# A two-layer block with attention in between: its middle stage walked in pairs of tiles, rows normalised by ScalarE, keys placed once for all rows, and the inverse softmax sums widened by ScalarE

## The chip, the cores and the metric

The kernel runs on one core of a Trainium2 chip. The metric is the device time of one execution in microseconds. Three runs of the kernel before gave 343.91, 344.03 and 345.38; the median is 344.03.

## The reference, cut to what matters

All tensors are fp32; 1024 tokens of width 256.

```python
x = x + 0.5 * ffn(layernorm(x))      # routed mixture: 8 experts, top 2, inner width 176, plus a shared one of 352
x = x + attention(layernorm(x))      # 16 heads in 4 key groups, head width 16, window of 128 tokens, bias bo
x = x + 0.5 * ffn(layernorm(x))

def attention(x):
    Q = (x @ Wq).reshape(B, T, 4, 4, 16); K = (x @ Wk).reshape(B, T, 4, 16); V = (x @ Wv).reshape(B, T, 4, 16)
    scores = einsum('btgqd,bsgd->bgqts', Q, K) / sqrt(16.)
    scores = where((j <= i) & (i - j < 128), scores, -1e30)
    p = softmax(scores, axis=-1)
    return einsum('bgqts,bsgd->btgqd', p, V).reshape(B, T, 256) @ Wo + bo
```

## The kernel before

The 1024 tokens are 8 tiles of 128 rows, or 4 pairs, or 2 halves. Nearly every product is made with operands split into a high part (fp32r, written by ScalarE) and a low part (the rest, written by VectorE), so that a product of two split operands is three matmuls (`product`, L937). Each engine has its own program, in the order of the code; semaphores join them. The program has three parts: ffn(0), attention, ffn(1). No planner sets the order: it is written out by hand, engine by engine.

**End of ffn(0).** The products of the experts are scattered to `y_dram`; SP reads them back as `yab`, four pairs, and VectorE's `combine(0, b)` adds each pair into `x` (L1496). Meanwhile TensorE runs `keep_clock(FILL)`, 76 matmuls of zeros into a bank that nobody reads.

**The middle stage** makes the inputs of attention. VectorE: after two pairs are combined, statistics of a half (`bn`, `variance`), the inverse deviation with ScalarE (`inv_std`, L672 and L674, then `inverses`, L1286 to L1289), and `rows` (L1294), which writes the normalised rows `xa`. TensorE transposes them (`prep`, L917), ScalarE copies the high part `xh` (L679), VectorE subtracts for the low part `xl` (L1319). TensorE then makes, for each half, the keys (bank 4), the values of four tiles (L1111, bank 7) and four queries (banks 5 and 6). ScalarE splits keys (L822) and scales each query bank twice (L828 into `pcur`, L830 into `prob`, which are free until attention begins); VectorE joins the two to `qs` (L1614). ScalarE and GpSimd make the split values and value differences `vc`, `vdc` (L836, L839, L624 to L629). GpSimd adds the output bias to `x` (L635), eight tiles in a row.

**Transport by SP.** [...] `place_keys(h)` moves a half of `kh` and `kl` into `keys` by 8 DMAs (L449); `tile_keys` copies a window of 256 keys for each tile into a ring `kring` by 2 DMAs (L458), in two planes whose other rows are zero; `tile_queries` fills `qring` by 8 DMAs a tile (L466), and `tile_values` by 2 (L472).

**Attention** runs over 32 units, one for each tile and group; four units are a tile. A unit u: TensorE `scores` (L1142, L1144); VectorE `pick_max` (L1589, L1592); ScalarE four exponentials with sums (L850); TensorE `turn` (L1154, one step of the loop later); ScalarE `probs_high` (L867) and VectorE `probs_low` (L1634); GpSimd the masked copies `pcur` (L644); TensorE the values (L1168, L1176). Once in four units: VectorE inverts the sums (`invert`, L1643) and spreads them to 512 columns (`widen`, L1649, in unit 4t+5), TensorE turns them (`turn_sums`, L1182, in step 4t+6), ScalarE copies them (`inverse_sums`, L875, ahead of that unit's `probs_high`), VectorE multiplies (`normalise`, L1664), ScalarE and GpSimd split the heads (L881, L653), TensorE projects them (`project`, 12 matmuls of L937) and VectorE adds them to `x` (L1669). In the last units the statistics and rows of the next layer norm are already made, in pairs; `highs_pair(0)` (L687) stands inside unit 28, behind its exponentials.

Of the kernel before, what the change touches and what calls it, by code (L numbers as in the profile page):

```python
# [14 lines left out]
P = 128  # L15
T = 1024
TT = T // P
H = 256
# [34 lines left out]
FILL = 76  # L53
# [19 lines left out]
def macaron_kernel(nc, x_in, w_blocks, w_small, row_kind, router_bias, out_bias, out):  # L73
    with ExitStack() as ctx:
# [27 lines left out]

        xa = sb("xa", [P, TT, ROW])
# [28 lines left out]
        nt = sb("nt", [P, 2, TT])  # L132
        maskb = sb("maskb", [P, TT, E], BF16)
# [30 lines left out]
        with ExitStack() as attn_stack:  # L164
# [5 lines left out]
            keys = sb("keys", [P, 2, T], F32R, attn_stack)  # L170
# [3 lines left out]

            kring = sb("kring", [P, 2, 2, 2, 2 * P], F32R, attn_stack)
# [44 lines left out]
        s_xn = sem("s_xn")  # L220
        s_xt = sem("s_xt")
# [58 lines left out]
        s_tkeys = [sem(f"s_tkeys{k}") for k in range(2)]  # L280
# [37 lines left out]
        def down_bank(t, b):  # L318

            return bank[((0, 1), (7, 1))[t][b]]  # L320

# [66 lines left out]
        def _(sp):  # L388
# [52 lines left out]
            def place_keys(h):  # L441
# [3 lines left out]
                for d in range(2):  # L445
                    for c in range(2):
                        for g in range(2):
                            to, fr = 2 * GR * g + GR * d, 2 * GR * c + GR * g
                            sp.dma_start(keys[to:to + GR, c, cs].bitcast(F32), (kh, kl)[d][fr:fr + GR, cs].bitcast(F32))\  # L449
                              .then_inc(s_keys[h], 16)  # L450


            def tile_keys(i, k):
                alone = isinstance(i, int) and i == 0
                w = slice(0, P) if alone else bass.ds(i * P - P, 2 * P)
                for g in range(2):
                    rows = slice(2 * GR * g, 2 * GR * (g + 1))
                    sp.dma_start(kring[rows, k, :, g, (P if alone else 0):2 * P].bitcast(F32), keys[rows, :, w].bitcast(F32))\  # L458
                      .then_inc(s_tkeys[k], 16)

            def tile_queries(i, k):
                for c in range(2):
# [19 lines left out]
            sp.wait_ge(s_keys[0], 8 * 16)  # L482
            for i in range(2):
                tile_keys(i, i)
# [5 lines left out]
            tile_queries(1, 1)  # L490
            tile_values(1, 1)
            place_keys(1)
            sp.wait_ge(s_keys[1], 8 * 16)
            for i in range(2, TT):
                k = i % 2
                sp.wait_ge(s_qs, 2 * QG)
                sp.wait_ge(s_qk, 4 * i - 4)
                tile_keys(i, k)
                tile_queries(i, k)
                sp.wait_ge(s_vcl, 4)  # L500
# [3 lines left out]
            for k in range(2):  # L504
                sp.wait_ge(s_tkeys[k], 2 * 16 * PAIRS)
# [14 lines left out]
        def _(pool):  # L520
# [96 lines left out]
            for g in range(2):  # L617
                other = slice(2 * GR * (1 - g), 2 * GR * (2 - g))
                pool.memset(kring[other, :, :, g, :].bitcast(F32), 0.0).then_inc(s_krz, 1)
                pool.wait_ge(s_krz, g + 1)  # L620
            for h in range(2):
# [1154 lines left out]
```

## Time and profile before

| | us |
|---|---|
| median of three runs | 344.03 |
| the profiled execution, whole | 347.45 |
| its span, first to last instruction | 345.7 |
| expert products of ffn(0) end, filler begins | 103.94 |
| first `combine` | 111.42 |
| first product of the middle stage | 122.83 |
| first score (unit 0) | 143.16 |
| first score of tile 2 (unit 8) | 164.16 |
| DVE / PE / ACT / POOL busy, share of the span | 78 / 88 / 57 / 51 % |

Times of the trace count from the start of the span. Names are PE for TensorE, PEld for its weight loads, DVE for VectorE, ACT for ScalarE, POOL for GpSimd, SPq for the queue from which SyncE issues DMAs. PEclk is the share of the full 2.4 GHz that TensorE's clock was granted.

### The profile page before, as it was taken

To read this page: it belongs to the slowest core of one execution; us is meant where nothing else is said; L and a number is where in the kernel's file an instruction comes from. 1 tells how busy PE (TensorE), PEld (TensorE's weight loads), DVE (VectorE), ACT (ScalarE), POOL (GpSimd) and SP (SyncE) were. 2 spreads that over 40 slices of the span, in tenths; PEclk is the share of its full clock that TensorE was granted. 3 is DMA by queue.
4 is the path that set the end of the run, shared out by engine and by line. 5 is a ranking of instruction groups with operands and counts; after the bars stand their busy time and mean duration, and the time that the engine had idled before them with its cause. 6 is when DMAs were issued, how large, how long until landed. Compare 5 with 4: busy or idle time off the path is not lost.

```text
span 345.7 us, 6969 instructions
## 1 busy us (share of the span) xinstructions
PE 302.9 (88%) x1886; PEld 250.7 (73%) x1891; DVE 270.7 (78%) x740; ACT 198.1 (57%) x606; POOL 176.8 (51%) x251
## 2 busy tenths in 40 slices
PE   7898998899999999797999998599899989999900
PEld 2676977799984567586877886477688879999800
DVE  3888997865667988679898999799878868666646
ACT  2456854567651045779889886774465445566500
POOL 7227733666672053665666465434077317666720
PEclk9898999999999999969999999999999999999975
DMA  6959556243314203443444343730023542423145
GB/s 213 290 146 275 192 163 202 67 125 110 87 69 157 114 2 91 107 94 97 114 114 108 75 99 68 218 119 2 1 92 109 173 126 67 145 86 94 63 179 214
DMA packets 53045, 42.03 MB, mean 122 GB/s; under 512 B 14347, under 2 KB 47887, under 8 KB 52880
## 3 DMA queue, kind: packets, MB, share of 16 engines
q1 hardware_dynamic: 49264, 33.12, 34.2%
q0 software_dynamic: 3744, 8.47, 6.6%
q8 instruction: 17, 0.28, 0.4%
q14 instruction: 20, 0.16, 0.1%
HBM read 21.54 MB, written 13.60 MB: 102 GB/s over the span
## 4 chain that ended last, share of the span: by engine, by line
PE 36%; DVE 25%; DMA 12%; issue 9%; POOL 9%; ACT 6%; SPq 1%; POOLq 0%; DVEq 0%; ACTq 0%
PE psum L937 17%; PE psum L1047 6%; POOL y_dram L586 4%; DMA y_dram<-y,yi 4%; ACT prob L850 4%; POOL xg_dram L568 3%; DVE psum L1589 3%; DMA xg<-xg_dram 3%; DVE nmax L1592 3%; PE psum L1040 2%; DMA yab<-y_dram 2%; PE psum L1168 2%; DVE pall L1634 2%; DMA x<-x_in 2%; POOL yi L580 1%
## 5 line engine op out<-in xcount | busy, mean ns | idle before, releaser
L586 POOL DMA_INDIRECT y_dram<-y,yi x46 | 48.7, 1058 | 37.6 <-ACT y L746 18.2
L644 POOL TENSOR_SCALAR_AFFINE_SELECT pcur<-pall 128x512 fp32r<-128x512 f32 x64 | 42.0, 658 | 39.1 <-ACT pall L867 24.9
L850 ACT ACTIVATE prob<-psum,nmax 128x128 f32<-128x128 f32 x128 | 45.3, 366 | 12.6 <-DVE nmax L1592 12.3
L568 POOL DMA_INDIRECT xg_dram<-xa,idx x32 | 33.5, 1047 | 31.9 <-DVE idx L1397 22.7
L1040 PE MATMUL psum<-dnw,uh 128*128 x184 | 38.7, 303 | 0.7 <-DVE uh L1490 0.7
L1047 PE MATMUL psum<-zeros 128*128 128x512 bf16 x146 | 36.1, 400 | 1.8 <-POOL zeros L522 1.5
L937 PE MATMUL psum<-guh,th 128*128 x92 | 33.6, 366 | 2.9 <-DVE tl L1473 2.9
L732 ACT ACTIVATE sg<-psum 128x176 f32<-128x176 f32 x46 | 14.6, 318 | 29.2 <-PE psum L937 29.2
L937 PE MATMUL psum<-gul,th 128*128 x92 | 29.8, 324 | 0.0
L937 PE MATMUL psum<-guh,tl 128*128 x92 | 29.8, 324 | 0.0
L1040 PEld LDWEIGHTS psum<-dnw,uh 128*128 128x128 f32 x184 | 28.1, 189 | 1.7 <-issue 1.5
L1047 PEld LDWEIGHTS psum<-zeros 128*128 128x128 bf16 x151 | 14.9, 101 | 18.7 <-issue 3.0
L1473 DVE TENSOR_TENSOR tl<-psum,th 128x256 fp32r<-128x256 f32 x46 | 19.4, 423 | 11.4 <-ACT th L725 11.0
L1481 DVE TENSOR_TENSOR hr<-psum,sg 128x128 f32<-128x128 f32 x46 | 13.3, 289 | 18.4 <-ACT sg L732 18.4
L580 POOL TENSOR_SCALAR yi<-xg,rowp 128x1 int32<-128x1 f32 x46 | 20.3, 442 | 14.2 <-DMA xg<-xg_dram 11.9
L1168 PE MATMUL psum<-pall,vprev 128*128 128x512 f32 x64 | 23.6, 451 | 3.8 <-DVE pall L1634 2.2
L850 ACT ACTIVATION_READ_ACCUMULATOR prob<-psum,nmax 128x1 f32 x128 | 26.0, 203 | 0.0
L1589 DVE COPY_PREDICATED psum<-sel_q,psum 128x512 f32<-128x512 int32 x32 | 22.0, 688 | 3.7 <-PE psum L1144 2.4
L746 ACT ACTIVATE y<-psum 128x256 f32<-128x256 f32 x46 | 17.7, 384 | 11.5 <-PE psum L1040 10.8
L725 ACT ACTIVATE th<-psum 128x256 fp32r<-128x256 f32 x46 | 17.5, 380 | 11.5 <-PE psum L1005 11.5
L1592 DVE TENSOR_REDUCE nmax<-psum 128x4 f32<-128x512 f32 x32 | 22.1, 691 | 1.1
L1634 DVE TENSOR_TENSOR pall<-psum,pall 128x512 fp32r<-128x512 f32 x32 | 21.9, 684 | 1.4 <-ACT pall L867 1.2
(255 smaller groups left out, 909.8 us busy)
## 6 DMA issues: line engine op xcount, KB each, us to landing
xg<-xg_dram SPq DMA_DIRECT2D x46, 130.0 KB, 2.2
graw<-w_blocks SPq DMA_DIRECT2D x22, 256.0 KB, 4.5
yab<-y_dram SPq DMA_DIRECT2D x8, 512.0 KB, 5.1
qring<-qs SPq DMA_DIRECT2D x64, 64.0 KB, 2.0
xg_dram<-padrow SPq DMA_DIRECT2D x17, 130.0 KB, 2.7
kring<-keys SPq DMA_DIRECT2D x14, 128.0 KB, 2.3
wsm<-w_small SPq DMA_DIRECT2D x1, 1216.0 KB, 6.9
sraw<-w_blocks SPq DMA_DIRECT2D x3, 384.0 KB, 6.0
```

What stands on the lines that cost most here:

```text
L568: pool.indirect_dma_start(xg_dram, bass.IndirectOffsetOnAxis(ap=idx[:, a, t:t + 1].bitcast(U32), axis=0), xa[:, t, :], None, bounds_check= ...
L580: pool.tensor_scalar(yi[:, s:s + 1], xg[:, s % XG, C_S0:C_S0 + 1], rowp[:, f, s:s + 1], xg[:, s % XG, C_ID:C_ID + 1], ALU.is_equal, ALU.ad ...
L586: pool.indirect_dma_start(y_dram, bass.IndirectOffsetOnAxis(ap=yi[:, s:s + 1].bitcast(U32), axis=0), y[:, s % YR, :], None, bounds_check=T ...
L644: pool.affine_select(out=pcur[:, s, w, :].rearrange("p (h q) -> p h q", h=QG), in_=pall[:, s, w, :].rearrange("p (h q) -> p h q", h=QG), c ...
L850: i = act.activation(prob[:, s, h * P:(h + 1) * P], bank[2 * s + h // 2][:, lo:lo + P], ACT.Exp, bias=nmax[:, s, h:h + 1], accum_out=psums ...
L937: i = pe.matmul(dst, left[a][c], right[b][c], start=first and c == 0 and n == 0, stop=c == chunks - 1 and n == 2, skip_group_check=not first)
L1040: i = pe.matmul(bank[s % 2][:, 0:H], row, dnw[:, bass.ds(e, 1), c, w, :].rearrange("p a n -> p (a n)"), start=n == 0, stop=n == 4)
L1047: pe.matmul(at, zeros[:, 0:P], zeros[:], start=True, stop=True)
L1168: pe.matmul(bank[6], vprev[:, r, cs], pall[:, s, w, :], start=o, stop=False, skip_group_check=True)
L1589: dve.copy_predicated(v[:, :, 0, :], sel_q[:].unsqueeze(1).to_broadcast([P, QG, P]).bitcast(I32), v[:, :, 1, :])\
L1592: dve.tensor_reduce(nmax[:, s, :], v[:, :, 0, :], AX_X, ALU.max, negate=True).then_inc(s_nm, 1)
L1634: dve.tensor_tensor(pall[:, s, 1, :], bank[4 + 3 * s], pall[:, s, 0, :].bitcast(F32), ALU.subtract).then_inc(s_pal, 1)
```

## The change

1. **Pairs.** VectorE makes statistics, inverses and a shift `nm = -mean * rs` for a pair of tiles as soon as the pair is combined. ScalarE writes the rows of all eight tiles of the middle stage, `xa = rs * x + nm`; VectorE's `rows` stays for the last layer norm. TensorE's products go by pairs where they can (values of a pair before the keys), the transposes of the last two pairs stand between the queries, `FILL` is 68 and the filler behind the transposes is 5 matmuls for 8.
2. **Queries.** The last four queries are split into the room of `xa` (`xaq` is the same memory), so that `pcur` and `prob` are free for the first units. Query 7 is made by TensorE in step 2 of attention, split by ScalarE in unit 1; VectorE joins queries 5 and 6 after unit 1 and query 7 after unit 5.
3. **Keys.** `keys` has the two planes with zeroed rows for all 1024 columns; `kring` and its 16 DMAs are gone, and the scores read a window of `keys`. GpSimd's two zeroing memsets are twice as long.
4. **Transport.** The second `place_keys` stands between the two halves of tile 1's query DMAs; from tile 2 on, SP waits for the second half of queries and values only at tile 4.
5. **GpSimd** adds the output bias to four tiles before the first low parts of the values, and to four after the last.
6. **Widening.** `widen` is an ACTIVATE in unit 4t+4 behind `probs_high`; `invert` moves up to unit 4t+4; `inverse_sums` stands behind `probs_high`. `highs_pair(0)` stands before unit 28.

```diff
-FILL = 76
+FILL = 68
+            xaq = sb("xaq", [P, TT, ROW], F32R, raw_stack)
-            keys = sb("keys", [P, 2, T], F32R, attn_stack)
+            keys = sb("keys", [P, 2, 2, T], F32R, attn_stack)
-            kring = sb("kring", [P, 2, 2, 2, 2 * P], F32R, attn_stack)
...
             tile_values(0, 0)
-            tile_queries(1, 1)
+            tile_queries(1, 1, range(1))
+            place_keys(1)
+            tile_queries(1, 1, range(1, 2))
             tile_values(1, 1)
-            place_keys(1)
-            sp.wait_ge(s_keys[1], 8 * 16)
...
+            def normalise_pair(b):
+                act.wait_ge(s_shift, b + 1)
+                for t in (2 * b, 2 * b + 1):
+                    i = act.activation(xa[:, t, 0:H], x[:, t, :], ACT.Identity, scale=rs[:, t:t + 1], bias=nm[:, t:t + 1])
+                i.then_inc(s_xn, 1)
...
+                if u == 1:
+                    queries_high(7)
+                if u:
+                    probs_high(u - 1, 1 - s, u < 3)
+                if u % 4 == 0 and t >= 0:
+                    widen(t)
                 if u % 4 == 1 and t >= 0:
                     inverse_sums(t)
-                if pair is not None:
-                    highs_pair(pair)
-                if u:
-                    probs_high(u - 1, 1 - s, u < 3)
...
+            def widen(i):
+                if i:
+                    act.wait_ge(s_rt, i)
+                act.wait_ge(s_rd, i + 1)
+                act.activation(rexp[:], rsums[:].rearrange("p g h -> p h g").unsqueeze(3).to_broadcast([P, QG, KV, GR]),
+                               ACT.Copy).then_inc(s_rexp, 1)
...
-                unit(u, 0 if u == UNITS - 4 else None)
+                unit(u)
+                if u == UNITS - 5:
+                    highs_pair(0)
...
+            mid_values(0)
+            mid_keys(0)
+            mid_queries(0)
+            mid_queries(1)
+            mid_values(1)
+            prep(1, 1, slice(0, 1))
+            mid_queries(2)
+            prep(1, 1, slice(1, 2))
+            mid_queries(3)
+            mid_values(2)
+            pe.wait_ge(s_xl, PAIRS + 4)
+            mid_queries(4)
+            mid_values(3)
+            mid_keys(1)
+            mid_queries(5)
+            mid_queries(6)
...
             combine(0, 0)
+            mid_bn(0)
             combine(0, 1)
-            dve.wait_ge(s_fin, 2)
-            bn(half_tiles(0))
-            variance(half_tiles(0))
-            norm_half(1, 0)
+            mid_bn(1)
+            mid_shift(0)
+            mid_shift(1)
             combine(0, 2)
             lows(1, 0)
+            mid_bn(2)
             combine(0, 3)
+            mid_shift(2)
+            mid_bn(3)
...
-                if u % 4 == 1 and t >= 0:
-                    invert_sums(t, t % 2)
                 if u >= 2:
                     probs_low(u - 2, u % 2)
+                if u % 4 == 0 and t >= 0:
+                    invert(t, t % 2)
```

How instructions move. ScalarE at the start of the middle stage, before (`lnv` and `rs` are the inverse deviation, `kh` the keys, `pcur` and `prob` the two scalings of a query):

```order
L672 ACTIVATE lnv<-ve 128x4
L674 ACTIVATE rs<-lnv 128x4
L679 ACTIVATE xh<-psum 128x2x256 x2
L672 ACTIVATE lnv<-ve 128x4
L674 ACTIVATE rs<-lnv 128x4
L822 ACTIVATE kh<-psum 128x512
L828 ACTIVATE pcur<-psum 128x512
L830 ACTIVATE prob<-psum,kinds 128x512
L828 ACTIVATE pcur<-psum 128x512
L830 ACTIVATE prob<-psum,kinds 128x512
L679 ACTIVATE xh<-psum 128x2x256 x2
```

and the same place of the changed kernel, behind the inverse deviations of the first two pairs:

```order
L684 ACTIVATE xa<-x,nm,rs 128x256 x4
L690 ACTIVATE xh<-psum 128x2x256 x2
L677 ACTIVATE lnv<-ve 128x2
L679 ACTIVATE rs<-lnv 128x2
L831 ACTIVATE kh<-psum 128x512
L839 ACTIVATE pcur<-psum 128x512
L840 ACTIVATE prob<-psum,kinds 128x512
L684 ACTIVATE xa<-x,nm,rs 128x256 x2
L677 ACTIVATE lnv<-ve 128x2
L679 ACTIVATE rs<-lnv 128x2
L839 ACTIVATE pcur<-psum 128x512
L840 ACTIVATE prob<-psum,kinds 128x512
```

Eight ACTIVATEs that write rows stand between the copies, and the second half's high parts now come one pair at a time, behind a query each. SP at the start of attention, before:

```order
L449 DMA keys<-kh 32x512 x4
L449 DMA keys<-kl 32x512 x4
L458 DMA kring<-keys 64x2x128 x2
L458 DMA kring<-keys 64x2x256 x2
L466 DMA qring<-qs 32x4x128 x8
L472 DMA vprev<-vc 128x4x32
L472 DMA vdiff<-vdc 128x4x32
L466 DMA qring<-qs 32x4x128 x8
L472 DMA vprev<-vc 128x4x32
L472 DMA vdiff<-vdc 128x4x32
L449 DMA keys<-kh 32x512 x4
L449 DMA keys<-kl 32x512 x4
```

and now:

```order
L458 DMA keys<-kh 32x512 x4
L458 DMA keys<-kl 32x512 x4
L467 DMA qring<-qs 32x4x128 x8
L473 DMA vprev<-vc 128x4x32
L473 DMA vdiff<-vdc 128x4x32
L467 DMA qring<-qs 32x4x128 x4
L458 DMA keys<-kh 32x512 x4
L458 DMA keys<-kl 32x512 x4
L467 DMA qring<-qs 32x4x128 x4
L473 DMA vprev<-vc 128x4x32
L473 DMA vdiff<-vdc 128x4x32
```

The copies into `kring` are gone, and the second half of the keys stands ahead of half of tile 1's queries. VectorE once in a tile of attention, before:

```order
L1589 COPY_PREDICATED psum<-sel_q,psum 128x4x128
L1592 TENSOR_REDUCE nmax<-psum 128x4
L1643 RECIPROCAL rsums<-psums 128x16
L1649 COPY rexp<-rsums 128x512
L1634 TENSOR_TENSOR pall<-psum,pall 128x512
```

and now, one unit earlier in the tile:

```order
L1723 TENSOR_TENSOR pall<-psum,pall 128x512
L1730 RECIPROCAL rsums<-psums 128x16
L1681 COPY_PREDICATED psum<-sel_q,psum 128x4x128
L1684 TENSOR_REDUCE nmax<-psum 128x4
L1723 TENSOR_TENSOR pall<-psum,pall 128x512
```

The reciprocal stands behind the low part of the previous unit but one, and the copy to 512 columns is no longer on VectorE.

## Rows read from the trace of the kernel before

**Rows 1.** Busy time of each engine (PE, PEld, DVE, ACT, POOL) by stretch: middle stage

```profile
121.00:134.00 13.00, 12.00 (x64) 8.76 (x61) 11.49 (x30) 7.07 (x16) 6.66 (x8) 1.00 0.16 37
```

**Rows 2.** Timeline, end of ffn(0) to first product: start, duration, instruction

```profile
103.94 16.35 PE L1047 MATMUL psum<-zeros 128*128 128x512 bf16 x74
...
111.42 3.50 DVE L1496 SCALAR_TENSOR_TENSOR x<-yab,wts,x 128x256 f32<-128x256 f32 x8 [1.61 <-DMA yab<-y_dram]
...
117.48 0.16 DVE L1286 SCALAR_TENSOR_TENSOR nt<-ve,rs 128x4 f32<-128x4 f32 x1 [0.51 <-ACT rs L674]
...
118.08 1.38 DVE L1294 TENSOR_SCALAR xa<-x,mv,rs 128x256 f32<-128x256 f32 x4
...
120.13 1.04 PE L917 MATMUL psum<-ident,xa 128*128 128x128 f32 x8
...
122.83 0.47 PE L937 MATMUL psum<-xh,ah 128*128 128x512 f32 x1
```

**Rows 3.** Timeline of DVE, statistics of one pair, late in attention

```profile
216.70 0.74 DVE L1266 BATCH_NORM_STATS2 bst<-x 128x6 f32<-128x256 f32 x2
...
217.84 0.69 DVE L1589 COPY_PREDICATED psum<-sel_q,psum 128x512 f32<-128x512 int32 x1
```

**Rows 4.** ACT by line, 120 to 145: count, busy us, mean ns, idle before

```profile
L830 ACT ACTIVATE prob<-psum,kinds 128x512 f32<-128x512 f32 x8 | 5.5, 684 | 0.0
L828 ACT ACTIVATE pcur<-psum 128x512 fp32r<-128x512 f32 x8 | 4.8, 599 | 3.5 <-PE psum L937 3.4
...
L836 ACT ACTIVATE vc<-vf 128x256 fp32r<-128x256 f32 x2 | 0.8, 413 | 0.0
```

**Rows 5.** Chain that ended last, second half's products: start, us, what

```profile
135.82 1.74 PE psum L1111 x16
137.56 5.75 PE psum L937 x24
```

**Rows 6.** Timeline of SP's queue at the start of attention

```profile
137.64 5.21 SPq L466 DMA_DIRECT2D qring<-qs  x8
...
151.03 3.19 SPq L449 DMA_DIRECT2D keys<-kh  x4
...
160.06 5.19 SPq L466 DMA_DIRECT2D qring<-qs  x8
```

**Rows 7.** DMA issues of the page: count, KB each, us to landing

```profile
qring<-qs SPq DMA_DIRECT2D x64, 64.0 KB, 2.0
```

**Rows 8.** Timeline of PE: first score, first score of tile 2, next unit

```profile
143.16 0.23 PE L1141 MATMUL psum<-negs 128*128 128x128 bf16 x1
...
164.16 0.71 PE L1144 MATMUL psum<-kring,qring 128*128 128x256 f32 x4 [1.10 <-issue]
...
166.08 0.64 PE L1144 MATMUL psum<-kring,qring 128*128 128x256 f32 x4
```

**Rows 9.** Busy time by stretch, first units; PEclk is the seventh figure

```profile
144.00:148.00 4.00, 1.75 (x17) 1.61 (x16) 3.66 (x5) 2.11 (x10) 4.00 (x6) 0.96 0.47 99
148.00:155.00 7.00, 6.69 (x31) 5.91 (x31) 4.66 (x7) 5.47 (x26) 4.96 (x8) 0.53 0.42 92
```

**Rows 10.** Chain that ended last, projections of two tiles running

```profile
181.29 1.41 PE psum L937 x12
...
192.13 1.41 PE psum L937 x12
```

**Rows 11.** By line, 165 to 215, five tiles

```profile
L850 ACT ACTIVATE prob<-psum,nmax 128x128 f32<-128x128 f32 x72 | 25.5, 366 | 4.9 <-DVE nmax L1592 4.9
...
L1649 DVE COPY rexp<-rsums 128x512 f32<-128x512 f32 x5 | 3.5, 697 | 0.9 <-DVE rsums L1643 0.5
...
L1182 PEld LDWEIGHTS psum<-ident,rexp 128*128 128x128 f32 x20 | 2.1, 140 | 2.1 <-DVE rexp L1649 2.1
```

**Rows 12.** Timeline of PE and DVE, units 28 to 31

```profile
223.59 0.69 DVE L1312 TENSOR_TENSOR xl<-psum,xh 128x512 fp32r<-128x512 f32 x1 [1.52 <-ACT xh L687]
...
236.73 0.85 DVE L1649 COPY rexp<-rsums 128x512 f32<-128x512 f32 x1
```

More of the change, by code:

```diff
@@ L320, in down_bank, with query_parts @@
             return bank[((0, 1), (7, 1))[t][b]]
+        def query_parts(n, high, low):
+            if n < QG:
+                return [v[:, n % 2, :].rearrange("p (a n) -> p a n", a=2) for v in (qh, qb)]
+            return [v[:, at + 2 * (n % 2):at + 2 * (n % 2) + 2, 0:H] for v, at in ((high, 0), (low, 4))]
         def head_parts(i):
@@ L448, in place_keys, with tile_queries @@
                             to, fr = 2 * GR * g + GR * d, 2 * GR * c + GR * g
-                            sp.dma_start(keys[to:to + GR, c, cs].bitcast(F32), (kh, kl)[d][fr:fr + GR, cs].bitcast(F32))\
+                            sp.dma_start(keys[to:to + GR, c, g, cs].bitcast(F32), (kh, kl)[d][fr:fr + GR, cs].bitcast(F32))\
                               .then_inc(s_keys[h], 16)
[L453 to L462, printed above, removed]
+            def tile_queries(i, k, part=range(2)):
+                for c in part:
                     for d in range(2):
@@ L840, in unit, with queries_high @@
-            def unit(u, pair=None):
+            def queries_high(n):
+                high, low = query_parts(n, xaq, xa)
+                from_bank = bank[5 + n % 2].rearrange("p (a n) -> p a n", a=2)
+                act.wait_ge(s_qp, n + 1)
+                if n >= 2:
+                    act.wait_ge(s_qs, n - 1)
+                act.activation(high, from_bank, ACT.Copy, scale=QK_SCALE).then_inc(s_qh, 1)
+                act.activation(low, from_bank, ACT.Copy, scale=kinds[:, 0:1]).then_inc(s_qb, 1)
@@ new lines, in _ @@
+            mid_inv_std(1)
+            normalise_pair(0)
+            normalise_pair(1)
+            highs(1, 0)
+            mid_inv_std(2)
+            keys_high(0)
+            queries_high(0)
+            normalise_pair(2)
+            mid_inv_std(3)
+            queries_high(1)
+            normalise_pair(3)
+            highs(1, 1, slice(0, 1))
+            queries_high(2)
+            highs(1, 1, slice(1, 2))
+            queries_high(3)
+            queries_high(4)
+            values_high(0)
@@ L842, in unit @@
+            differences_high(0)
+            keys_high(1)
+            queries_high(5)
+            values_high(1)
+            queries_high(6)
+            differences_high(1)
+            def unit(u):
                 s, t = u % 2, u // 4 - 1
@@ L1691, in _ @@
                 step(u, 0 if u == UNITS - 4 else None)
+                if u == 1:
+                    queries(5)
+                    queries(6)
+                if u == 5:
+                    queries(7)
                 if u in (UNITS - 6, UNITS - 1):
```

207 lines of the change are left out of this document (102 added, 105 removed).

## The prediction

> **What bounds the kernel now.** I read the chain that ended last first, then busy time by stretch, then the timeline of each engine through the middle stage and two tiles of attention, and the groups of instructions by line for single prices. The reader is to see three things.
>
> From the first combine at 111.42 to the first product at 122.83 VectorE works almost alone: combine, statistics, inverse, rows. TensorE's 74 recorded fillers run 16.35 us from 103.94 and end just before the transposes at 120.13 [rows 2]. In the stretch that follows VectorE is busy 11.49 of 13 us, ScalarE 7.07 [rows 1]: there is room on ScalarE.
>
> From 135.82 on TensorE is the chain, 16 value matmuls in 1.74 us and 24 product matmuls in 5.75 [rows 5], up to the first score at 143.16. Then SP sets the pace: it issues the first tile's queries at 137.64 (8 in 5.21 us), the second half of the keys at 151.03, tile 2's queries at 160.06 [rows 6], and unit 8 starts at 164.16 [rows 8]. TensorE idles before that: busy 1.75 of 4 us from 144, and from 148 to 155 the granted clock is 0.53, so mostly the 1.2 GHz level [rows 9].
>
> From there a tile takes about 10.8 us (projection at 181.29, the next at 192.13) [rows 10]. What TensorE waits for once a tile is the widened sums, 2.1 us over five tiles, which VectorE makes between two units' maxima; ScalarE is idle 4.9 us for `nmax` [rows 11].
>
> **The change part by part.** I carry the trace's own times through the new order, engine by engine. Everything up to 111.42 is as before: no wait of VectorE hangs on the filler.
>
> *Rows by pairs.* Combine of a pair costs 3.50 / 2 = 1.75 us [rows 2]; statistics of a pair, from the first instruction to the one behind them, 217.84 - 216.70 = 1.14 [rows 3]; three inverse steps 118.08 - 117.48 = 0.6 [rows 2], plus 0.15 for the new shift, 0.75. So the shifts of pairs 0 and 1 are ready at 111.42 + 1.75 + 1.14 + 1.75 + 1.14 + 0.75 = 117.95 and at 118.7. A row of ScalarE is not in the trace. A copy of 128x256 from SBUF costs 413 ns; a scale taken from a column costs 684 - 599 = 85 ns more [rows 4], and the row has two such columns: 413 + 170 = 583 ns. Bounds: 413, were the columns free, and 684, the 128x512 copy with one column. I take 583, as the sum is of like parts, and 1.1 us a pair, because neighbours overlap a little. Rows are then ready at 119.1 and 120.2 (before: four in 1.38 us from 118.08 on VectorE). The filler is 68 / 76 of 16.35 = 14.6 us and ends near 118.6, out of the way. Transposes, copies (0.5 each) and low parts (0.65 each) give pair 0 at 121.4 and pair 1 at 122.05; five fillers end at 121.8, and the first values start there: 1.0 us earlier than 122.83.
>
> *A rule against it.* The Trainium skill, page ScalarE: Activation LUTs, section Rules for kernel authors, gives adding and multiplying to VectorE, which it calls up to about three times faster. By that rule the eight rows would be lost time: 0.58 against 1.38 / 4 = 0.35 us each, some 0.9 us for the four rows that stand on the path. The trace decides otherwise, as VectorE is the busy engine there [rows 1].
>
> *Products.* TensorE: a product of six matmuls 5.75 / 4 = 1.44, eight value matmuls 1.74 / 2 = 0.87 [rows 5]. Values, keys and query 0 end at 121.8 + 0.87 + 1.44 + 1.44 = 125.55. From there ScalarE is the chain, in its order: query (0.6 + 0.6) 1.2, rows 1.1, inverse deviation 0.45, query 1.2, rows 1.1, high part 0.5, query 1.2, high part 0.5, together 7.25; with one low part of 0.65 on VectorE TensorE can start query 4 at 133.45. Query 4, values, keys, queries 5 and 6 are 4 x 1.44 + 0.87 = 6.63: unit 0 can start at 140.1. VectorE joins queries 2 and 3 behind the low part, about 0.75 each, at 134.95; four of the first tile's eight DMAs are issued in 2.6 us and land 2.0 later [rows 6, 7], 139.55, just in front. First score 140.1 for 143.16: 3.1 us.
>
> *Transport.* SP from 134.95: first tile 5.25, its values 1.35, half a tile 2.6, keys 5.6 (the first four took 3.19, and four queries' DMAs take 2.6 [rows 6], between which the rest should lie), the other half 2.6 (issued by 152.4, landed at 154.4), values 1.35, so that tile 2's queries begin at 153.8 for 160.06, 6.2 earlier. That the ring's copies go saves 1.3 us of SP's queue a tile and the wait for the keys to land before them. What is queued behind the keys is the second half of tile 1: units 6 and 7 wait for it until 154.4. At full clock a unit takes 166.08 - 164.16 = 1.92 us [rows 8], and units 0 to 5 with query 7 between them end near 152, so this costs some 2 us that were not there; it is inside the 6.2. Unit 8 is then at 158.0 if the clock holds, and near 160 if TensorE again runs 7 us at 0.53, which lost it 6.69 / 2 = 3.3 us of work [rows 9], part of it under the waits for DMAs. TensorE is still only half busy there (three units' scores, query 7), so I take 159.0: 5.2 us earlier than 164.16. Bounds 4 and 6.2. GpSimd's longer zeroing (about 2 us more) and its bias adds end before their readers need them; if not, the values of tile 0 come up to 1 us late, under the same DMA waits.
>
> *Widening.* VectorE loses 697 ns a tile, and TensorE its wait of 2.1 / 5 = 0.4 us [rows 11]; ScalarE gets a copy of 128x512, 0.6 us as L828 [rows 4], and had 4.9 / 5 = 1.0 us idle a tile [rows 11]. The nearest bound above is 0.7 us a tile; below, 0.3 us lost, if the copy falls in front of exponentials that were ready. What is late next is the projection, 1.41 us of TensorE [rows 10], or ScalarE. I take 0.5 us for five tiles: 2.5.
>
> *High part before unit 28.* VectorE idled 1.52 us for it [rows 12]; now it stands in front of the exponentials: 1.4. *Last widening*, 0.85 us on VectorE in front of the last low part [rows 12]: 0.4, half of it, since logits hide the rest.
>
> Sum: 5.2 + 2.5 + 1.4 + 0.4 = 9.5 us. The profiled execution took 347.45, so 338.0 in its terms; it lies 3.4 above the median of 344.03, and I cannot place that difference in a stage, so the terms are carried over as differences: **344.0 - 9.5 = 334.5**. Later parts shift as a whole: the weights of ffn(1) are loaded by SP behind the last tile and come earlier by as much.
>
> **The rivals.**
>
> *ScalarE becomes the bound of a tile.* For it: it gets 0.6 us a tile, and its exponentials are already the chain between `nmax` and the turned probabilities. Against: 1.0 us idle a tile [rows 11]. Then the 2.5 become a loss of 0.5 to 1, and half of the 1.4 stays: 5.2 - 0.7 + 0.7 + 0.2 = 5.4 less, 338.6; range 337.5 to 341.
>
> *The first units give the start back.* If the second half of tile 1's queries, behind eight key DMAs, comes later than worked out (each of the sixteen issues ahead may stretch), and the clock falls too, unit 8 starts 2 us earlier and not 5; with half of the rest, 2 + 2 = 4 at most, 340 to 343.
>
> *Slower: the clock.* With unit 0 earlier and its followers bound to DMAs, TensorE is busy under half of the time from 140 to 148, as it was before the clock fell to 0.53 [rows 9]. If there it falls and stays low into the tiles, whose units TensorE fills, each of these costs 1.92 us more [rows 8]. The 9.5 are eaten after five such units beyond those the kernel before also had; with seven it is 344.0 - 9.5 + 13.4 = 348. Against: from 155 on the clock was full again, and the units after it kept TensorE busy. The Trainium skill, page TensorE: Matmul & The Clock Gate, section HAM oscillation, says the same of kernels with recurring waits for DMAs: each idle stretch lowers the clock again.
>
> *Better.* No low clock at all and 0.7 us in every tile: 6.2 + 3.5 + 1.5 + 0.8 = 12, 332 or a little under.
>
> **How the numbers follow.** As worked out 0.65 (its own range 331.5 to 337.5), ScalarE the bound 0.18, start given back 0.07, slower 0.06, better 0.04. The range 330.5 to 341 takes in the first two, the better case and a little of the third, about 0.88. A run of this kernel tells 0.5% (1.7 us) from no change: faster than 342.3 are the first, second and fifth cases and nearly half of the third, 0.90; within it 0.04; slower 0.06.
>
> **What would show it.** First values near 1 us, unit 0 near 3 us and unit 8 near 5 us earlier than in the rows; units 6 and 7 behind the second half of tile 1's query DMAs; projections 10.3 apart and no wait of PE for `rexp`; VectorE not idle for `xh` at unit 28. Wrong would be a first score no earlier than 142, projections still 10.8 apart with ScalarE never idle, or a granted clock of 0.5 behind unit 8.

## The result and the profile after

The changed kernel took 341.16 us (median of 20 runs, 337.47 to 343.61) against 344.22 of the kernel before beside it (20 runs): a ratio of 0.9883, 95% interval 0.9861 to 0.9904, or 4.0 us less by the ratio. The ratio is of the runs within 1.5% of each kernel's fastest; the two medians of all 20 runs are 3.1 us apart. The forecast was 334.5, 9.5 us less, with a range that ended at 341.0: right in its sign, 5.5 us short in its size.

| profiled execution | before | after |
|---|---|---|
| span | 345.7 | 339.4 |
| mean granted clock | 0.960 | 0.962 |
| first combine | 111.42 | 108.91 |
| from it: first score / unit 8 / unit 31 / end | 31.74 / 52.74 / 119.23 / 234.28 | 28.11 / 48.52 / 116.37 / 230.49 |
| a tile: (unit 23 - unit 11) / 3 | 10.46 | 10.66 |

What lies before the first combine is not touched by the change, and its 2.5 us are scatter: two kernels with the old middle stage (experiments 4 and 5) had it at 108.87 and 109.51. The prediction could not place the 3.4 us by which its profile lay above the median; most of them lie here. From 10 to 30 us the mean granted clock was 0.83 in this profile of before, 0.91 in that of after. All places below are counted from the first combine.

The timeline of after by the same places as [rows 2, 8] (start, duration, instruction):

```profile
108.91 1.80 DVE L1573 SCALAR_TENSOR_TENSOR x<-yab,wts,x 128x256 f32<-128x256 f32 x4 [1.59 <-DMA yab<-y_dram]
...
115.63 2.07 ACT L684 ACTIVATE xa<-x,nm,rs 128x256 f32<-128x256 f32 x4 [0.21 <-DVE nm L1659]
...
119.14 0.41 PE L1163 MATMUL psum<-wv,xh 128*128 128x128 f32 x1
...
137.02 0.23 PE L1213 MATMUL psum<-negs 128*128 128x128 bf16 x1
...
157.43 0.64 PE L1216 MATMUL psum<-keys,qring 128*128 128x256 f32 x4
```

The first values start 10.23 us behind the combine, the first score 28.11, unit 8 48.52. The four rows on ScalarE take 2.07 us, 0.52 each. Two more stretches of TensorE answer to [rows 9] (busy PE, PEld, DVE, ACT, POOL; then PEclk):

```profile
142.00:146.00 4.00, 2.99 (x18) 2.76 (x17) 3.45 (x6) 3.48 (x15) 3.14 (x5) 0.63 0.44 110
146.00:150.00 4.00, 4.00 (x15) 3.48 (x15) 2.59 (x4) 2.67 (x10) 1.27 (x2) 0.52 0.41 100
```

From 143.0 to 149.8 the clock is at its 1.2 GHz level, as it was before in these units. A second profile of the same kernel (`after_repeat`) has it full in both stretches, and its unit 8 comes at 47.07, 1.45 us earlier.

Then the tiles. By line, 165 to 215, as [rows 11] (busy us, mean ns, then idle time before and what ended it):

```profile
L888 ACT ACTIVATE prob<-psum,nmax 128x128 f32<-128x128 f32 x71 | 25.4, 388 | 5.4 <-DVE nmax L1684 5.4
...
L985 PE MATMUL psum<-ah,oh 128*128 128x256 f32 x20 | 6.0, 301 | 3.6 <-ACT rden L922 3.6
...
L928 ACT ACTIVATE oh<-att 128x512 fp32r<-128x512 f32 x5 | 3.2, 634 | 2.0 <-PE psum L985 2.0
...
L1254 PE MATMUL psum<-ident,rexp 128*128 128x128 f32 x16 | 2.4, 273 | 0.0
...
L1254 PEld LDWEIGHTS psum<-ident,rexp 128*128 128x128 f32 x16 | 1.8, 141 | 0.0
...
L1750 DVE TENSOR_TENSOR x<-psum,x 128x256 f32<-128x256 f32 x5 | 2.1, 424 | 4.3 <-PE psum L985 4.3
```

The wait for `rexp` is gone. The 2.1 us of [rows 11] were idle time of the weight loads, which overlap the matmuls; for the matmuls themselves the view of before, same window, has 1.0 over five tiles:

```profile
L1182 PE MATMUL psum<-ident,rexp 128*128 128x128 f32 x20 | 3.3, 286 | 1.0 <-DVE rexp L1649 0.7
```

In its place the projection waits 3.6 us for `rden`, VectorE 4.3 us for the projection, and ScalarE 2.0. ScalarE is still idle 5.4 us for `nmax`: it is not full. The chain that ended last names the new wait in each tile; in [rows 10] the projection stood without it:

```profile
174.74 0.66 ACT rden L922
175.54 1.67 PE psum L985 x12
...
185.40 0.66 ACT rden L922
186.19 1.67 PE psum L985 x12
```

One tile, on ScalarE and TensorE:

```profile
183.04 0.65 ACT L913 ACTIVATE rexp<-rsums 128x512 f32<-128x512 f32 x1
...
184.92 0.64 ACT L907 ACTIVATE pall<-psum 128x512 fp32r<-128x512 f32 x1
185.40 0.65 ACT L922 ACTIVATE rden<-psum 128x512 f32<-128x512 f32 x1
...
186.19 0.36 PE L985 MATMUL psum<-ah,oh 128*128 128x256 f32 x1 [0.56 <-ACT rden L922]
```

The widening stands ahead of four exponentials and holds them 0.5 us; the copy `rden` is then put behind the high part `pall`, 0.48 us more. `project(t-1)` writes bank 5, which `rden` has still to read, and so it starts late.

Last, unit 28, as [rows 12] (VectorE, and GpSimd's one instruction beside it):

```profile
216.53 0.63 DVE L1389 TENSOR_TENSOR xl<-psum,xh 128x512 fp32r<-128x512 f32 x1
...
217.13 1.27 POOL L658 TENSOR_TENSOR ol<-att,oh 128x512 fp32r<-128x512 f32 x1
217.26 1.16 DVE L1365 TENSOR_TENSOR nt<-nt,rs 128x2 f32<-128x2 f32 x1
...
218.65 1.09 DVE L1371 TENSOR_SCALAR xa<-x,mv,rs 128x256 f32<-128x256 f32 x2
```

VectorE no longer idles for `xh`. But this step of the inverse (`nt`), 0.16 us before, takes 1.16 and ends with GpSimd's `ol` (218.42 and 218.40), and two rows take 1.09 for 0.74, beside GpSimd's next selection (`pcur`, 0.63 us from 218.64).

### The profile page after: what moved, and what is told of

Its sections match the earlier page's. It is cut to its first block, busy times and chain, and to the rows that moved or that the text cites. A ratio compares the mean times of both kernels' runs of the same rounds, so it can differ in the third digit from the quotient of the medians.

```text
span 339.4 us, 6957 instructions
## 1 busy us (share of the span) xinstructions
PE 299.4 (88%) x1880; PEld 249.2 (73%) x1880; DVE 265.6 (78%) x736; ACT 205.8 (61%) x626; POOL 176.1 (52%) x251
## 4 chain that ended last, share of the span: by engine, by line
DVE 23%; PE 22%; POOL 15%; ACT 14%; issue 12%; DMA 11%; SPq 0%; POOLq 0%; DVEq 0%; ACTq 0%
PE psum L985 14%; POOL y_dram L584 9%; ACT prob L888 8%; DMA y_dram<-y,yi 4%; POOL xg_dram L566 3%; POOL yi L578 3%; DVE x L1573 3%; DVE psum L1681 3%; DVE nmax L1684 2%; DMA xg<-xg_dram 2%; DMA yab<-y_dram 2%; ACT pall L907 2%; DVE xa L1371 1%; DMA x<-x_in 1%; DVE bst L1343 1%
## 5 line engine op out<-in xcount | busy, mean ns | idle before, releaser
L649 POOL TENSOR_SCALAR_AFFINE_SELECT pcur<-pall 128x512 fp32r<-128x512 f32 x64 | 41.3, 649 | 40.3 <-ACT pall L907 29.7
L1095 PE MATMUL psum<-zeros 128*128 128x512 bf16 x140 | 34.5, 400 | 1.5 <-POOL zeros L520 1.5
L888 ACT ACTIVATION_READ_ACCUMULATOR prob<-psum,nmax 128x1 f32 x128 | 28.2, 220 | 0.0
L1550 DVE TENSOR_TENSOR tl<-psum,th 128x256 fp32r<-128x256 f32 x46 | 19.4, 423 | 10.8 <-ACT th L736 10.5
L1095 PEld LDWEIGHTS psum<-zeros 128*128 128x128 bf16 x140 | 13.9, 102 | 17.5 <-issue 3.3
L736 ACT ACTIVATE th<-psum 128x256 fp32r<-128x256 f32 x46 | 17.5, 380 | 10.9 <-PE psum L1053 10.8
```

Source lines behind the costliest of these rows:

```text
L649: pool.affine_select(out=pcur[:, s, w, :].rearrange("p (h q) -> p h q", h=QG), in_=pall[:, s, w, :].rearrange("p (h q) -> p h q", h=QG), c ...
L888: i = act.activation(prob[:, s, h * P:(h + 1) * P], bank[2 * s + h // 2][:, lo:lo + P], ACT.Exp, bias=nmax[:, s, h:h + 1], accum_out=psums ...
L1095: pe.matmul(at, zeros[:, 0:P], zeros[:], start=True, stop=True)
```

## The experiments

All twelve runs, with the two kernels. Each ratio is to the runs of before made beside it on the same chip (medians 344.07 to 345.15). Columns 4 to 8 are of the profiled execution, counted from the first combine, "tile" as above (experiment 2: units 12 to 24). "At 0.965" takes out the mean granted clock of a run: over 148 runs of the study, with one level for each set of runs (three for before) and one slope for all (least squares), a run is 1.83 us shorter for each 0.01 of clock more, and 0.79 us of scatter is left; the level of six runs is then known to about 0.6. It is a guide and not a second measurement, as the clock of the span also depends on what the kernel does.

| kernel | median, us | ratio to before (95%) | first score | unit 8 | tile | unit 31 | end | at 0.965 |
|---|---|---|---|---|---|---|---|---|
| before | 344.22 | 1 | 31.74 | 52.74 | 10.46 | 119.23 | 234.28 | 343.2 to 343.7 |
| after | 341.16 | 0.9883 (0.9861-0.9904) | 28.11 | 48.52 | 10.66 | 116.37 | 230.49 | 341.1 |
| after_repeat | 339.90 | 0.9880 (0.9838-0.9922) | 28.09 | 47.07 | 10.66 | 114.82 | 227.74 | 341.1 |
| 1 copy ahead | 336.66 | 0.9785 (0.9738-0.9832) | 28.13 | 47.18 | 10.19 | 112.49 | 225.60 | 338.1 |
| copy_first_repeat | 339.76 | 0.9885 (0.9835-0.9935) | 28.09 | 48.66 | 10.17 | 114.79 | 229.58 | 339.0 |
| 2 projection later | 340.89 | 0.9895 (0.9852-0.9938) | 28.18 | 47.40 | 10.51 | 116.12 | 229.06 | 341.9 |
| 3 middle stage alone | 338.85 | 0.9822 (0.9779-0.9864) | 28.13 | 47.26 | 10.27 | 113.81 | 227.48 | 339.1 |
| 4 widening, swap, high part on before | 345.93 | 1.0032 (1.0000-1.0063) | 31.96 | 53.25 | 10.74 | 121.18 | 235.03 | 345.2 |
| 5 swap alone on before | 345.03 | 1.0013 (0.9985-1.0042) | 32.01 | 52.68 | 10.60 | 120.67 | 233.79 | 344.9 |
| 6 middle stage and high part | 340.26 | 0.9857 (0.9804-0.9910) | 28.13 | 47.29 | 10.28 | 114.55 | 228.68 | 339.5 |
| 7 copy ahead, fillers | 338.79 | 0.9813 (0.9772-0.9855) | 28.09 | 46.74 | 10.18 | 111.94 | 226.40 | 339.1 |
| 8 copy ahead, rows on VectorE | 341.70 | 0.9898 (0.9846-0.9951) | 32.10 | 52.04 | 10.18 | 117.23 | 230.01 | 341.6 |
| 9 copy ahead, heads between | 336.98 | 0.9807 (0.9769-0.9845) | 28.13 | 46.80 | 10.18 | 110.62 | 225.55 | 336.9 |
| 10 middle stage, high part, swap | 339.91 | 0.9884 (0.9846-0.9922) | 28.12 | 47.27 | 10.47 | 115.88 | 229.36 | 340.9 |

(One of the six runs of experiment 6 took 582.8 us; its ratio and its value at 0.965 leave that run out, and the median of the other five is 339.56. What happened in it is not known.)

**1. The copy ahead again** (`e1_copy_first`).

```diff
+                if u % 4 == 1 and t >= 0:
+                    inverse_sums(t)
                 if u:
                     probs_high(u - 1, 1 - s, u < 3)
                 if u % 4 == 0 and t >= 0:
                     widen(t)
-                if u % 4 == 1 and t >= 0:
-                    inverse_sums(t)
```

> The changed kernel with one thing put back: ScalarE copies the turned sums (rden) ahead of the high part of the probabilities in units 4t+5, as the kernel before does; ScalarE still widens the sums, and all else is as changed. Theory 1 (the projection of tile t-1 writes the bank that the turned sums fill, so it waits for that copy, which the change put last): the projection starts right behind the values again, the idle of TensorE ahead of L985 (3.6 us over five tiles for rden) falls under 1 us, tiles 10.2 to 10.4 us apart where the changed kernel has 10.66, some 1.5 to 2.5 us in all: 0.981 to 0.984 of the kernel before, where the changed one has 0.988. Theory 2 (ScalarE has no room for the widening copy, wherever it and the copy of the turned sums stand): tiles stay 10.6 to 10.8 apart, ratio 0.986 to 0.990.

The tile is 10.19, just under the 10.2 to 10.4 of theory 1, with every instruction of ScalarE still there. Its timeline at the same place:

```profile
181.56 0.79 PE L1248 MATMUL psum<-pcur,vdiff 128*128 128x512 f32 x2
181.63 0.64 ACT L922 ACTIVATE rden<-psum 128x512 f32<-128x512 f32 x1
182.11 0.65 ACT L907 ACTIVATE pall<-psum 128x512 fp32r<-128x512 f32 x1
...
182.42 0.36 PE L985 MATMUL psum<-ah,oh 128*128 128x256 f32 x1
```

The copy ends with the values (182.27 and 182.35), and the projection follows at once. Theory 2 falls: it was the order, not the amount of work.

**2. The projection one unit later** (`e2_project_later`), for tiles up to 4 (`head_slot` is 3 for them, else 2), with the split of the heads and `add_heads`:

```diff
-                if u % 4 == 2 and t >= 1:
+                if u % 4 == head_slot(t) and t >= 1:
                     project(t - 1)
```

> The changed kernel with its order on ScalarE untouched, but the projection of tiles 0 to 3's successors (and with it the split of the heads on ScalarE and GpSimd and the adding of the heads on VectorE) one unit later, in units 4t+7 and not 4t+6, for tiles up to 4. Theory 1: ScalarE's work is the same, only the one who waited for it comes later, so the wait goes: no idle of TensorE for rden, tiles 10.0 to 10.3 apart, 0.980 to 0.984 of the kernel before. Theory 2: ScalarE is as full as before, tiles 10.6 to 10.8 apart, 0.986 to 0.990.

Missed by theory 1 as it stood: the projection no longer waits, but a tile is 10.51. `rden` has a second reader: VectorE's `normalise` needs it to empty bank 6, and the values of the next tile wait for that.

```profile
184.15 0.65 ACT L925 ACTIVATE rden<-psum 128x512 f32<-128x512 f32 x1
...
184.96 0.68 DVE L1747 TENSOR_TENSOR att<-psum,rden 128x512 f32<-128x512 f32 x1
...
185.79 0.70 PE L1243 MATMUL psum<-pall,vprev 128*128 128x512 f32 x2 [0.73 <-DVE att L1747]
```

So a late `rden` costs whichever reader comes first; moving one reader only names the next.

**3 and 4. The two halves of the change apart.** Experiment 3 puts the widening, the copy and the high part back where the kernel before has them; experiment 4 puts these three alone into the kernel before.

```diff
-                if u % 4 == 0 and t >= 0:
-                    widen(t)
...
+                if u % 4 == 1 and t >= 0:
+                    invert(t, t % 2)
+                    widen(t)
                 if u >= 2:
                     probs_low(u - 2, u % 2)
-                if u % 4 == 0 and t >= 0:
-                    invert(t, t % 2)
...
-                unit(u)
-                if u == UNITS - 5:
-                    highs_pair(0)
+                unit(u, 0 if u == UNITS - 4 else None)
```

> The middle stage of the change alone: rows by pairs on ScalarE, keys over all rows, transport; the widening stands on VectorE again, the copy of the turned sums ahead of the high part, and the high part of pair 0 inside unit 28, as in the kernel before. Theory 1: the whole gain of the change is the middle stage's, some 4.2 us at unit 8, and the tiles behind it are as before (10.25 to 10.85 apart): 0.986 to 0.989, no slower than the whole change and perhaps 0.5 to 1.5 us faster. The prediction's own step (widening worth 2.5 us, the high part 1.4) would make it 4 us slower than the changed kernel: 0.998 to 1.0.

> The kernel before with the other half of the change alone: ScalarE widens the inverse sums, copies the turned sums behind its high part, and splits pair 0's high part behind unit 27; the middle stage is the old one. Theory 1: the wait of the projection for rden costs what the wait for rexp gave, 0 to 1.5 us slower in the tiles, with the high part's gain of about 1 against it: 0.998 to 1.004. The prediction's step: 4 us faster, 0.988. Theory 2: the same size as theory 1, but with ScalarE never waiting for nmax in the tiles.

The middle stage alone is at 0.9822, better than the 0.986 to 0.989 expected, and its unit 8 5.5 us earlier than before. The whole change is not better than this half (at equal clock 341.1 for 339.1). The other half alone gains nothing, 1.0032, with a tile of 10.74; ScalarE still idles 4.1 us for `nmax` from 165 to 215, which theory 2 ruled out. (The diff is experiment 3's, on the changed kernel; the copy moves as in experiment 1. Experiment 4 makes the same edits the other way round on the kernel before.)

**5 and 10. The swap alone**, with VectorE widening: on the kernel before, and on the new middle stage with the high part behind unit 27.

```diff
-                if u % 4 == 1 and t >= 0:
-                    inverse_sums(t)
...
                 if u:
                     probs_high(u - 1, 1 - s, u < 3)
+                if u % 4 == 1 and t >= 0:
+                    inverse_sums(t)
```

> The kernel before with one edit of the change alone: ScalarE copies the turned sums behind the high part of the probabilities in units 4t+5; VectorE still widens, the middle stage is the old one. Theory 1 (the copy's two readers, the projection and VectorE's normalising that frees bank 6 for the next tile's values, stand on the path of a tile): a tile 0.3 to 0.6 us longer, 2 to 4 us in all, 1.005 to 1.012 of the kernel before. Theory 2 (only ScalarE's added copy costs): no change, 0.998 to 1.002.

> The middle stage and the high part of the change with the widening on VectorE, and the copy of the turned sums behind the high part of the probabilities: the fourth corner beside VectorE widens, copy ahead (340.3, or 0.986), ScalarE widens, copy ahead (0.9785) and the whole change (ScalarE widens, copy behind, 0.988). The theory as it now stands, after the swap alone made no difference in the kernel before: the swap costs only where ScalarE's widening already stands ahead of the exponentials; with VectorE widening, TensorE waits for the widened sums longer than for the copy, and the swap is hidden. Then tiles as without the swap (10.2 to 10.3 apart) and 0.984 to 0.988. If the swap costs by itself: tiles 10.6 to 10.7 apart, 0.992 to 0.996.

Neither theory as written. By the ratios the swap shows little by itself: 1.0013, and 0.9884 beside 0.9857 with intervals that overlap. In the tiles it costs 10.60 - 10.46 = 0.14 and 10.47 - 10.28 = 0.19, under half of what it costs where ScalarE widens (10.66 - 10.18 = 0.48). Experiment 5 shows why:

```profile
188.70 0.61 ACT L867 ACTIVATE pall<-psum 128x512 fp32r<-128x512 f32 x1
188.78 0.66 PE L1182 MATMUL psum<-ident,rexp 128*128 128x128 f32 x4 [0.72 <-DVE rexp L1649]
189.47 0.60 ACT L875 ACTIVATE rden<-psum 128x512 f32<-128x512 f32 x1 [0.16 <-PE psum L1182]
189.96 0.63 PE L1176 MATMUL psum<-pcur,vdiff 128*128 128x512 f32 x2
190.42 0.28 PE L937 MATMUL psum<-ah,oh 128*128 128x256 f32 x1
```

TensorE waits 0.72 us for VectorE's `rexp`, and when it has turned the sums (189.44) the high part is done (189.31): the copy waits for TensorE and not TensorE for the copy. When ScalarE widens, that wait is gone and the exponentials are 0.5 us later, and the same order of two instructions is on the path.

The time from unit 8 to unit 27 tells more than the ratios, because the clock was full there in every profile, and the four corners stand apart in it (us):

| | copy ahead of the high part | copy behind it |
|---|---|---|
| VectorE widens | 50.6 (before), 50.3 (experiments 3 and 6) | 51.8 (experiment 5), 51.5 (10) |
| ScalarE widens | 50.6 (experiment 1), 50.5 (its repeat, 7, 8, 9) | 53.1 and 52.9 (after and `after_repeat`), 53.2 (experiment 4) |

So the swap costs 1.2 us here even where VectorE widens (at equal clock the whole runs give 1.3 and 1.4), and 2.5 where ScalarE does. ScalarE's widening by itself, with the copy ahead, gains nothing: 50.5 for 50.3.

**6. The middle stage with the high part behind unit 27** (`e6_high_part_on_middle`), VectorE widening, the copy ahead; the edit against experiment 3:

```diff
-                unit(u, 0 if u == UNITS - 4 else None)
+                unit(u)
+                if u == UNITS - 5:
+                    highs_pair(0)
```

> The middle stage of the change and the high part of pair 0 behind unit 27, with the widening on VectorE and the copy of the turned sums ahead of the high part of the probabilities: against the middle stage alone (0.9822) it prices the high part, against the change with the copy ahead (0.9785) it prices the widening. From the traces so far: the high part is worth 1.0 us and the widening 0.1 us a tile and 0.5 at the last, so 337.8 or 0.979 to 0.980. By the prediction's terms the high part gives 1.4 and the widening 2.9: 0.978, with the change 2.9 us below it, which it is not if this run is at 0.979.

The 0.979 to 0.980 expected is missed, and in time the high part shows no gain: at equal clock 339.5 where experiment 3 has 339.1. In the profiles unit 30 comes at 106.99 where experiment 3 has 108.62, and unit 31 at 114.55 where it has 113.81; the clock was at its lower level for part of this stretch in both, so the loss at unit 31 is not settled by them. Against experiment 1 the widening is worth 0.09 us a tile, and nothing from unit 8 to unit 27, as the table above shows.

**7. Fillers for the clock** (`e7_fillers`).

```diff
                 if u == 2:
                     mid_queries(7)
+                    pe.wait_ge(s_qb, 7)
+                    keep_clock(4, bank[5])
...
                 if u == 3:
+                    keep_clock(4, bank[5])
```

> The change with the copy ahead, and eight filler matmuls of zeros on TensorE (0.22 us each) in its two idle places of 1.0 us between units 1 and 3, into bank 5, which holds nothing then. If the fall of the granted clock in the first units, seen in the profiles of the kernel before and of the changed one but not in that of the change with the copy ahead, hangs on these idle places and comes in part of the runs, then the clock is full there in every run, the mean granted clock is 0.975 to 0.979 in all runs, and the median falls by 1 to 2 us, to 0.973 to 0.975 of the kernel before. If the clock falls for another reason, the clocks scatter from 0.960 to 0.978 as they do without the fillers, and the ratio is 0.978 to 0.982.

Not as hoped: clocks of 0.961 to 0.973 in its six runs, 338.79 us and 0.9813, as the second reading said. In its profile the first units run at full clock and unit 8 is at 46.74, yet the clock falls elsewhere (below).

**8. Rows on VectorE** (`e8_rows_on_vector`).

```diff
-                dve.scalar_tensor_tensor(out=nm[:, ts], in0=mv[:, ts, 0], scalar=-1.0, in1=rs[:, ts],
-                                         op0=ALU.mult, op1=ALU.mult).then_inc(s_shift, 1)
+                rows(ts)
```

> The change with the copy ahead, but the rows of the middle stage on VectorE, in pairs, behind the inverse of each pair (0.35 us a row as in the kernel before, where ScalarE takes 0.52): the rule that adding and multiplying belongs on VectorE, put to the test. If VectorE is the busy engine there, as the prediction has it: the first product no later, since two pairs' rows come 0.3 us sooner, but combine of pair 2 and all behind it 1.4 us later and of pair 3 2.1, of which the first score gets 0.5 to 1.5: 0.981 to 0.983. If the rule holds here too: first score and time at or under the same kernel with rows on ScalarE, 0.976 to 0.979.

(ScalarE no longer runs `normalise_pair` here.) The first score is 4.0 us later, more than either reading expected, and with it the time. Two rows took 0.74 us where nothing stood beside them, and 2.36 for pair 2 (VectorE, with GpSimd's zeroing, then TensorE's transposes of pair 3):

```profile
115.42 0.74 DVE L1361 TENSOR_SCALAR xa<-x,mv,rs 128x256 f32<-128x256 f32 x2
...
123.76 2.36 DVE L1361 TENSOR_SCALAR xa<-x,mv,rs 128x256 f32<-128x256 f32 x2
```

```profile
123.32 1.17 POOL L609 MEMSET vprev<- 128x1280 f32 x1 [19.52 <-DVE x L1563]
124.43 1.31 POOL L610 MEMSET vdiff<- 128x1280 f32 x1
```

```profile
130.24 1.01 PE L955 MATMUL psum<-ident,xa 128*128 128x128 f32 x4 [2.01 <-DVE xa L1361]
```

TensorE waited 2.01 us for the last rows, and from 130 to 134 its granted clock was 0.57, where after has it full: part of the 4.0 us may be the clock's. On ScalarE two rows took 1.08 in this place. The rule of the Trainium skill (page ScalarE: Activation LUTs, section Rules for kernel authors) that adding and multiplying belongs on VectorE does not hold here for the time, though a row by itself is faster on VectorE (0.37 us for 0.52). The page's figure of up to three times is for bf16, and these rows are f32.

**9. GpSimd's heads between its selections** (`e9_heads_between`).

```diff
                 for w, there in ((0, s_pah), (1, s_pal)):
+                    if w and between is not None:
+                        heads_low(between)
                     pool.wait_ge(there, u + 1)
```

(`between` is set in unit 27 alone, and the call behind unit 26 goes.)

> The change with the copy ahead, and on GpSimd the low part of tile 5's heads (ol, 1.27 us) not behind unit 26's two selections but between the two of unit 27. In the kernels whose high part stands behind unit 27, a step of the inverse on VectorE in unit 28 (nt, 0.16 us elsewhere) took 1.16 to 1.22 us and ended within 0.03 us of the end of this very instruction on GpSimd; the theory is that the gain of the high part was given back to this collision. Then nt takes 0.16 to 0.2 us again, VectorE's maximum of unit 29 starts about 1 us earlier against unit 28's score, unit 31 starts 0.7 to 1.0 us earlier against unit 27, and the ratio is 0.974 to 0.977 where the change with the copy ahead had 0.9785. If nt is long for another reason, it stays at 1.1 to 1.2 us wherever GpSimd's instruction stands; and if the projection of tile 5 then waits for the low part, unit 31 gains nothing.

The mechanism is shown, on VectorE and GpSimd:

```profile
212.17 0.16 DVE L1367 TENSOR_TENSOR nt<-nt,rs 128x2 f32<-128x2 f32 x1
...
212.57 0.74 DVE L1373 TENSOR_SCALAR xa<-x,mv,rs 128x256 f32<-128x256 f32 x2
```

```profile
214.15 1.28 POOL L660 TENSOR_TENSOR ol<-att,oh 128x512 fp32r<-128x512 f32 x1
```

Unit 31 comes 110.62 - 97.25 = 13.37 behind unit 27, for 112.49 - 97.75 = 14.74 in experiment 1: 1.37 us, more than the 0.7 to 1.0 expected. The ratio missed the band given, 0.9807, but beside it on the same chip experiment 1 had 0.9885. The Trainium skill (page SBUF — State Buffer, section SBUF: two separate sides) tells of a pair of ports that VectorE and GpSimd lock against each other for a whole instruction, VectorE's part being instructions in a 2-port mode, or with two SBUF inputs against a GpSimd instruction that reads SBUF; the trace agrees, as `nt<-nt,rs` ended within 0.03 us of `ol<-att,oh`. Beside both kernels on one chip this one is the fastest, 336.98 for 344.07 and 339.90, and at equal clock it is the lowest of the table.

**The two repeats** (`after_repeat`, `copy_first_repeat`).

> The changed kernel again, on the same chip and beside the same runs of before as the three others: 0.986 to 0.990 by the first measurement; tiles 10.6 to 10.7 apart in its profile whatever the granted clock.

> The change with the copy ahead again, beside the changed kernel and with the same runs of before: 0.974 to 0.983 by the first measurement, and 2 to 4.5 us under the changed kernel; tiles 10.2 apart.

The tiles came out as said, 10.66 and 10.17. The medians did not: 339.90 and 339.76, no difference. The mean clocks were 0.970 and 0.960 in these runs, and the profile of the second shows where, beside that of the first experiment with the same code. Second, then first:

```profile
146.00:150.00 4.00, 4.00 (x15) 3.50 (x14) 2.65 (x4) 2.64 (x10) 1.27 (x2) 0.50 0.41 101
...
215.00:230.00 15.00, 12.24 (x68) 10.33 (x68) 12.42 (x26) 10.79 (x41) 6.75 (x11) 0.89 0.41 107
230.00:240.00 10.00, 9.81 (x63) 8.54 (x64) 8.01 (x25) 2.02 (x5) 1.51 (x2) 0.83 0.01 2
```

```profile
215.00:230.00 15.00, 12.48 (x83) 10.26 (x82) 13.59 (x33) 9.72 (x36) 6.11 (x9) 1.00 0.23 59
230.00:240.00 10.00, 9.34 (x60) 7.51 (x59) 8.96 (x33) 4.12 (x7) 0.47 (x1) 1.00 0.00 1
```

In the repeat unit 8 is 1.5 us later, and from unit 27 to the end it takes 229.58 - 99.16 = 130.42 for 225.60 - 97.75 = 127.85. So the order's gain of 0.48 us a tile is sure by the tiles, but at the median of six runs it can be hidden by where the clock fell. At equal clock the copy ahead is 2.1 to 3.0 us faster than the changed kernel, which fits the 2.5 us between units 8 and 27.

## Why the prediction was right or wrong

**First values and first score: right.** 1.2 us earlier against 1.0 (10.23 behind the combine for 122.83 - 111.42 = 11.41), 3.6 against 3.1. Two rows of ScalarE took 1.08 us against 1.1.

**Unit 8: right, within its bounds.** 4.2 us in the profile with the low clock, 5.7 in the one without, against 5.2 with bounds of 4 and 6.2. The mechanism holds too: SP begins tile 2's queries 41.78 behind the combine where it was 48.64, 6.9 us earlier against 6.2, and in `after_repeat` unit 6 waits 0.38 us and unit 8 0.61 for the DMAs of their queries. Alone, this half is worth 344.7 x (1 - 0.9822) = 6.1 us by the runs, some 4.5 at equal clock.

**Widening, the step that failed.** It said 0.5 us a tile for five tiles, 2.5, because TensorE's wait for `rexp` would go, and "what is late next is the projection, or ScalarE". The wait went. From unit 8 to unit 27 the tiles became 2.4 us longer together (53.1 and 52.9 in the two profiles for 50.6), and a tile 0.20 (10.66 for 10.46). Three things were wrong in the step.

- The size of the wait. 2.1 us was the idle time of the weight loads; the matmuls waited 1.0 us over five tiles. And from unit 11 to unit 23 of before TensorE was busy 30.29 of 31.37 us, so that it idled 0.36 us a tile in all, less than the 0.5 taken. (The 10.8 us read off for a tile was one of the longer spacings; the mean is 10.46.)
- The place of the new copy. ScalarE's idle time of 1.0 us a tile was counted as cover, but the copy stands ahead of exponentials that were ready, which the step's lower bound did name. Even in the better order of experiment 1 the widening gains nothing from unit 8 to 27: TensorE is busy 9.9 of 10 us in such a tile.
- The swap of `inverse_sums` and `probs_high`, which stood in the change with no term at all: nobody had asked who waits for `rden`. Beside the widening it costs 0.48 us a tile, 2.5 us from unit 8 to unit 27.

**High part before unit 28: the idle time went, part of the gain was given back.** VectorE's 1.52 us of waiting went as foreseen. From unit 27 to unit 31 it took 14.80 us in after for 15.87 before, with full clock in both: 1.07 us against 1.4. The last tiles' widening is also off VectorE in this stretch, so the high part's own share is not shown, and with VectorE widening (experiment 6) the times show none. The inverse moved beside GpSimd's `ol` and the rows beside its next selection, which took 1.0 + 0.35 us more; experiment 9 gets 1.37 back.

**Last widening, 0.4: not settled.** From unit 31 to the end, 115.05 before, 114.12 and 112.92 in two profiles after, 113.11 and 114.79 in two of experiment 1: scatter is larger than the term.

By the trace of after: unit 8 -4.22, unit 8 to 31 67.85 - 66.49 = +1.36, the rest -0.93; together -3.8 against -4.0 measured. Between unit 8 and unit 31 some 3.9 us were to be gained (2.5 + 1.4) and 1.4 were lost, a miss of 5.3; 4.9 of it lie between units 8 and 27, where the widening and the swap are.

**The rivals.** The measured time lies in the band of "The first units give the start back" (340 to 343), but that is luck: unit 8 came 4.2 and 5.7 us earlier, not 2. "ScalarE becomes the bound" (338.6) had the loss where it was, in the tiles, but 0.5 to 1 where 2.4 were lost, and not for its reason: ScalarE idled 5.4 us, and experiment 1 frees 0.48 us a tile with the same work. "Slower: the clock" was wrong in sign; the clock fell in the same place as before and was full behind it.

## What to carry to other kernels

When an edit swaps two instructions on an engine that is not the bound, list every reader of both, buffers that they free included, and price the wait of each: idle time of the engine says nothing about it. Read TensorE's wait from its matmuls, not from its weight loads, and let no term be larger than the idle time that the engine has there. When a wait is removed, see what it had covered: here the wait for `rexp` hid the copy's late place. Before moving work on VectorE into a gap, see what GpSimd does in that gap.

## What the hardware showed that was not expected

The changed kernel gave runs of 337.47 to 344.26 us, with mean clocks from 0.952 to 0.979; over all runs 1.83 us go with each 0.01. The profiles show two places in attention: its first units, where the clock was at its lower level for some 7 us in all three profiles with the old middle stage and for some 3 to 7 us in three of eleven with the new one, and the end of attention from 215 on, below full in six of these eleven, as the rows of `copy_first_repeat` show. A third place lies in ffn(0), between 10 and 30 us, in nine of the fourteen profiles. Fillers in the first place did not settle it, and what decides in a given run stays open.

A step of 128x2 on VectorE, 0.16 us alone, took 1.16 beside GpSimd's subtraction; two rows took 0.74 alone and 2.36 beside GpSimd's zeroing.
